# FFN of an adaLN block: batch 1's expert choice moves into PSUM, its gate logits behind the LoRA products of tile 4

**Profiler page.** The page is one execution under the profiler, slowest core; times in us unless marked ns, Lnnn a source line. Parts: engine busy times, 40 slices in busy tenths (PEclk is TensorE's granted clock), DMA queues, the critical chain, the costliest instruction groups (busy, mean ns, idle before and its releaser), DMA issues.

```text
span 451.6 us, 12339 instructions
## 1 busy us (share of the span) xinstructions
PE 430.1 (95%) x4513; PEld 310.7 (69%) x4513; DVE 360.4 (80%) x996; ACT 349.7 (77%) x643; POOL 340.6 (75%) x304
## 2 busy tenths in 40 slices
PE   8999999899999999999999999997999989999995
PEld 4557777687787887878878777886876444455554
DVE  5977888688888889888888998996966668547486
ACT  4687999879899899889989988997847374854351
POOL 5677899996699987669999986874423895474782
PEclk9998999899999999999999999999999999999999
DMA  8465335567231694524358431348110000000001
GB/s 285 152 205 199 95 95 154 142 173 166 72 118 49 188 188 139 144 54 136 79 145 183 136 83 38 118 133 150 26 25 0 1 1 1 1 1 0 25 23 49
DMA packets 57020, 44.86 MB, mean 99 GB/s; under 512 B 35768, under 2 KB 48512, under 8 KB 56960
## 3 DMA queue, kind: packets, MB, share of 16 engines
q1 hardware_dynamic: 56352, 43.41, 35.6%
q10 hardware_dynamic: 608, 0.66, 0.4%
HBM read 23.93 MB, written 11.54 MB: 79 GB/s over the span
## 4 chain that ended last, share of the span: by engine, by line
PE 66%; POOL 14%; ACT 5%; issue 5%; DVE 5%; DMA 3%; SPq 1%; ACTq 0%; DVEq 0%; POOLq 0%
PE ps L576 11%; PE ps L491 10%; PE ps L492 9%; PE ps L493 9%; PE ps L557 5%; PE ps L559 5%; PE ps L852 3%; PE ps L822 3%; PE ps L600 3%; PE ps L604 3%; PE ps L602 3%; POOL raw L1709 2%; POOL rot L1709 2%; POOL rot L1728 2%; DMA rot<-chunks 2%
## 5 line engine op out<-in xcount | busy, mean ns | idle before, releaser
L1399 DVE SCALAR_TENSOR_TENSOR pl<-ps,ph 128x512 f16<-128x512 f32 (+1 forms) x128 | 105.1, 821 | 22.7 <-ACT ph L1040 19.4
L1033 ACT ACTIVATE prob<-prob,least 128x512 f32<-128x512 f32 (+3 forms) x256 | 122.6, 554 | 0.4 <-DVE least L1391 0.4
L1391 DVE CUSTOM_DVE_ANT_0 prob<-ps,causal 128x512 f32<-128x512 f32 (+3 forms) x256 | 117.5, 484 | 5.9 <-PE ps L559 4.6
L1040 ACT ACTIVATE ph<-ps 128x512 f16<-128x512 f32 (+1 forms) x128 | 86.9, 700 | 23.8 <-PE ps L576 21.4
L576 PE MATMUL ps<-ident,prob 128*128 128x128 f32 x640 | 82.5, 275 | 0.7 <-DVE pl L1399 0.6
L557 PE MATMUL ps<-kT_h,qT 128*128 128x512 f16 (+3 forms) x256 | 76.5, 301 | 4.4 <-DVE least L1391 4.0
L576 PEld LDWEIGHTS ps<-ident,prob 128*128 128x128 f32 x640 | 69.5, 142 | 1.9 <-DVE pl L1399 1.3
L559 PE MATMUL ps<-kT_l,qT 128*128 128x512 f16 (+3 forms) x256 | 70.1, 301 | 0.0
L600 PE MATMUL ps<-vh,ph 128*128 128x65 f16 x640 | 65.6, 195 | 0.4 <-DVE pl L1399 0.4
L602 PE MATMUL ps<-vl,ph 128*128 128x64 f16 x640 | 65.6, 194 | 0.0
L604 PE MATMUL ps<-vh,pl 128*128 128x65 f16 x640 | 65.5, 194 | 0.0
(11 more groups left out here) (228 smaller groups left out, 1004.7 us busy)
## 6 DMA issues: line engine op xcount, KB each, us to landing
spill<-rot SPq DMA_DIRECT2D x20, 512.0 KB, 3.2
wst<-chunks SPq DMA_DIRECT2D x30, 256.0 KB, 4.4
qT<-spill SPq DMA_DIRECT2D x15, 512.0 KB, 3.6
kT_h<-spill SPq DMA_DIRECT2D x6, 256.0 KB, 4.0
xs<-x SPq DMA_DIRECT2D x2, 512.0 KB, 6.0
oT<-wmod SPq DMA_DIRECT2D x2, 512.0 KB, 8.8
raw<-chunks SPq DMA_DIRECT2D x4, 256.0 KB, 4.4
out<-xs SPq DMA_DIRECT2D x4, 256.0 KB, 2.1
```

Source lines behind the costliest of these rows:

```text
L1033: act.activation(prob[:, m % 2, c], prob[:, m % 2, c], ACT.Exp, bias=least[:, m % 2, qt:qt + 1], scale=-1.0).then_inc(exp_done, 1)
L1391: ins = dve.tensor_tensor_reduce(prob[:, m % 2, at:at + w], ps[:, bank, off:off + w], causal[:, S - w:S], -1.0 / HD ** 0.5, 3.0e38, ALU.ad ...
L1399: dve.scalar_tensor_tensor(out=pl[:, m % 2, c], in0=ps[:, PT_BANK:PT_BANK + 3, :].rearrange("p a b -> p (a b)")[:, c], scalar=PROB_SCALE, ...
```

**Starting point.**

| what | before |
|---|---|
| three runs | 449.06, 449.98, 451.19 us, median 449.98 |
| the profiled execution, its span | 453.38 us, 451.6 us |
| busy share of the span: TensorE, VectorE, ScalarE, GpSimd | 95%, 80%, 77%, 75% |
| 365 to 370 us: TensorE busy, granted clock | 4.11 of 5 us, 1.00 |
| 370 to 375 us: TensorE busy, granted clock | 4.01 of 5 us, 0.66 |
| 375 to 380 us: TensorE busy, granted clock | 5.00 of 5 us, 1.00 |
| 380 to 385 us: TensorE busy, granted clock | 4.28 of 5 us, 1.00 |
| 410 to 440 us: TensorE busy | 30.00 of 30 us |

**Reference program.**

```python
logits = xf @ gate_w.T                       # 8 experts
top_w, top_i = jax.lax.top_k(logits, 2)
routing = jax.nn.softmax(top_w, axis=-1)
base1, base3 = xf @ w1.T, xf @ w3.T
...
    h1 = base1 + xf @ A1.T @ B1.T * LORA_SCALE
    h3 = base3 + xf @ A3.T @ B3.T * LORA_SCALE
    act = jax.nn.silu(h1) * h3
    out = act @ w2.T + act @ A2.T @ B2.T * LORA_SCALE
    return (acc + we[:, None] * out, None)
```

**Change tried.** The rows of batch 1 are no longer kept in `hT`: ScalarE makes the float16 high part first and then writes the modulated rows back to the PSUM bank they came from, where VectorE reads them for the low part. Batch 1's logits stay in bank 6, and the intermediate values of its choice lie in bank 7; the copy of the logits to SBUF falls away. Two small VectorE operations are added: a second copy of the first maximum in PSUM, and a second making of the second choice in PSUM for the difference. TensorE takes the LoRA products of tile 4 before the gate logits. Its first `w2` products of batch 0, which write banks 6 and 7, wait for the end of the choice (`oh_d`), where they waited for the copy of the logits (`lg`).

```diff
@@ -895,9 +895,9 @@
                     if f < FT - 1:
                         if b > 0 or f > 0:
                             h_base(b, f + 1)
+                            h_lora(b, f + 1)
                             if b == 0 and f == 3:
                                 gate_logits(1)
-                            h_lora(b, f + 1)
                         if b == 0 and f == 4:
                             mask_transposes(1, (0,))
                     elif b == 0:
@@ -932,7 +932,7 @@
                     if b == 0:
                         if f == 4:
                             mask_transposes(1, (1,))
-                            pe.wait_ge(fs["lg"], 2)
+                            pe.wait_ge(fs["oh_d"], 2)
                             w2_products(0, (0,))
                             mask_transposes(1, (2,))
                             w2_products(0, (1,))
@@ -1112,10 +1112,16 @@
                     else:
                         act.wait_ge(fs["gate_mm"], 1)
                         act.wait_ge(fs["h2l"], DK)
-                    act.activation(hT[:, k, :], ps[:, bank0 + k, :], ACT.Identity, bias=modT[:, 6 + k, b:b + 1],
-                                   scale=modT[:, 8 + k, b:b + 1])
-                    act.activation(hT_h[:, b, k, :], ps[:, bank0 + k, :], ACT.Identity, bias=modT[:, 6 + k, b:b + 1],
-                                   scale=modT[:, 8 + k, b:b + 1]).then_inc(fs["h2h"], 1)
+                    def modulated(out):
+                        return act.activation(out, ps[:, bank0 + k, :], ACT.Identity, bias=modT[:, 6 + k, b:b + 1],
+                                              scale=modT[:, 8 + k, b:b + 1])
+
+                    if b == 0:
+                        modulated(hT[:, k, :])
+                        modulated(hT_h[:, b, k, :]).then_inc(fs["h2h"], 1)
+                    else:
+                        modulated(hT_h[:, b, k, :])
+                        modulated(ps[:, bank0 + k, :]).then_inc(fs["h2h"], 1)
 
             for n in range(FIRST_PERIOD, HEADS):
                 if 0 <= n + 1 < HEADS:
@@ -1468,47 +1474,67 @@
                     logits_out(0)
             W = HEADS // 8 - 1
 
-            def one(i):
-                return fsm[:, i, :, :]
-
-            def col(i):
-                return fs1[:, i, :].unsqueeze(2).broadcast_to([P, T, E])
+            def in_bank(bank, at, width=E):
+                o = ps[:, bank, at * E:at * E + T * width]
+                return o.rearrange("p (t e) -> p t e", t=T) if width > 1 else o
+
+            places = (
+                {"logits": fsm[:, 0, :, :], "masked": fsm[:, 2, :, :], "eq": fsm[:, 4, :, :], "rv": fsm[:, 5, :, :],
+                 "eq2": fsm[:, 6, :, :], "rv2": fsm[:, 7, :, :], "v1": fs1[:, 0, :], "v2": fs1[:, 1, :]},
+                {"logits": in_bank(6, 0), "masked": in_bank(7, 0), "eq": in_bank(7, T), "rv": in_bank(7, 2 * T),
+                 "eq2": in_bank(7, 3 * T), "rv2": in_bank(7, 4 * T), "v1": fs1[:, 0, :], "v2": fs1[:, 1, :], "v1 again": in_bank(7, 5 * T, 1),
+                 "again": in_bank(7, 6 * T)})
+            first_one, second_one = fsm[:, 1, :, :], fsm[:, 3, :, :]
+
+            def over_experts(v):
+                return v.unsqueeze(2).broadcast_to([P, T, E])
             revb = rev[:, :].unsqueeze(1).broadcast_to([P, T, E])
 
-            def first_max(k, logits, oh, vmax, names, scratch):
-
+            def first_max(b, logits, oh, index, names):
+
+                k, at = b + 1, places[b]
                 s_v, s_eq, s_rv, s_fi, s_oh = names
-                dve.tensor_reduce(fs1[:, vmax, :], one(logits), AX.X, ALU.max).then_inc(fs[s_v], 1)
+                dve.tensor_reduce(at[s_v], at[logits], AX.X, ALU.max).then_inc(fs[s_v], 1)
                 dve.wait_ge(fs[s_v], k)
-                dve.tensor_tensor(one(scratch), one(logits), col(vmax), ALU.is_equal).then_inc(fs[s_eq], 1)
+                dve.tensor_tensor(at[s_eq], at[logits], over_experts(at[s_v]), ALU.is_equal).then_inc(fs[s_eq], 1)
                 dve.wait_ge(fs[s_eq], k)
-                dve.tensor_tensor(one(scratch + 1), one(scratch), revb, ALU.mult).then_inc(fs[s_rv], 1)
+                dve.tensor_tensor(at[s_rv], at[s_eq], revb, ALU.mult).then_inc(fs[s_rv], 1)
                 dve.wait_ge(fs[s_rv], k)
-                dve.tensor_reduce(fs1[:, vmax + 8, :], one(scratch + 1), AX.X, ALU.max).then_inc(fs[s_fi], 1)
+                dve.tensor_reduce(fs1[:, index, :], at[s_rv], AX.X, ALU.max).then_inc(fs[s_fi], 1)
                 dve.wait_ge(fs[s_fi], k)
-                dve.tensor_tensor(one(oh), one(scratch + 1), col(vmax + 8), ALU.is_equal).then_inc(fs[s_oh], 1)
+                dve.tensor_tensor(oh, at[s_rv], over_experts(fs1[:, index, :]), ALU.is_equal).then_inc(fs[s_oh], 1)
                 dve.wait_ge(fs[s_oh], k)
 
             def first_choice(b):
-                k = b + 1
-                if b > 0:
-                    logits_out(b)
-                dve.wait_ge(fs["lg"], k)
-                first_max(k, 0, 1, 0, ("v1", "eq", "rv", "fi", "oh1"), 4)
-
-                dve.scalar_tensor_tensor(out=one(2), in0=one(1), scalar=-3.0e38, in1=one(0), op0=ALU.mult, op1=ALU.add)\
-                   .then_inc(fs["mk2"], 1)
+                k, at = b + 1, places[b]
+                if b == 0:
+                    dve.wait_ge(fs["lg"], 1)
+                else:
+                    dve.wait_ge(fs["gate_mm"], 2)
+                first_max(b, "logits", first_one, 8, ("v1", "eq", "rv", "fi", "oh1"))
+
+                dve.scalar_tensor_tensor(out=at["masked"], in0=first_one, scalar=-3.0e38, in1=at["logits"],
+                                         op0=ALU.mult, op1=ALU.add).then_inc(fs["mk2"], 1)
+                if b == 1:
+                    dve.tensor_copy(at["v1 again"], at["v1"]).then_inc(fs["v1"], 1)
                 dve.wait_ge(fs["mk2"], k)
 
             def second_choice(b):
-                k = b + 1
-                first_max(k, 2, 3, 1, ("v2", "eq2", "rv2", "fi2", "oh2"), 6)
-
-                dve.tensor_tensor(fs1[:, 3, :], fs1[:, 1, :], fs1[:, 0, :], ALU.subtract).then_inc(fs["dv"], 1)
+                at = places[b]
+                first_max(b, "masked", second_one, 9, ("v2", "eq2", "rv2", "fi2", "oh2"))
+
+                if b == 1:
+                    dve.wait_ge(fs["v1"], 3)
+                dve.tensor_tensor(fs1[:, 3, :], at["v2"], at["v1 again" if b == 1 else "v1"], ALU.subtract).then_inc(fs["dv"], 1)
 
             def choices_difference(b):
                 dve.wait_ge(fs["oh2"], b + 1)
-                dve.tensor_tensor(one(2), one(3), one(1), ALU.subtract).then_inc(fs["oh_d"], 1)
+                second = second_one
+                if b == 1:
+                    second = places[b]["again"]
+                    dve.tensor_tensor(second, places[b]["rv2"], over_experts(fs1[:, 9, :]), ALU.is_equal).then_inc(fs["oh2"], 1)
+                    dve.wait_ge(fs["oh2"], 3)
+                dve.tensor_tensor(fsm[:, 2, :, :], second, first_one, ALU.subtract).then_inc(fs["oh_d"], 1)
 
             def weights(b):
 
@@ -1552,7 +1578,7 @@
 
             def input_low(k):
                 dve.wait_ge(fs["h2h"], DK + k + 1)
-                dve.tensor_tensor(hT_l[:, 1, k, :], hT[:, k, :], hT_h[:, 1, k, :], ALU.subtract).then_inc(fs["h2l"], 1)
+                dve.tensor_tensor(hT_l[:, 1, k, :], ps[:, 6 + k, :], hT_h[:, 1, k, :], ALU.subtract).then_inc(fs["h2l"], 1)
 
             def activation_product(b, f, s):
```

**Forecast.** From 360 us on TensorE was taken to set the pace, nearly always busy until the tail. Gains of 3.4 us (logits stop and slow matmuls) and 0.8 us (choice) made 4.2 us less: 445.9 us, range 444.3 to 448.4.

**After the run.** Change in run time: -1.2%.

| what | before | after |
|---|---|---|
| median, 6 runs each | 449.52 us (448.40 to 451.19) | 444.46 us (443.76 to 447.58) |
| the profiled execution, its span | 453.38 us, 451.6 us | 443.76 us, 442.0 us |
| its mean granted clock | 0.987 | 0.997 |

The ratio is 0.9883, with a 95% interval of 0.9847 to 0.9918: 5.1 us less, between 3.7 and 6.9 us. The two spans differ by 9.6 us, but about half of that lies ahead of the changed code: ScalarE's first modulation of batch 1 starts at 365.59 us before and at 360.70 us after. The profiled execution of the kernel before took longer than any of its six timed runs.

What follows compares the result with a forecast made beforehand.

Steps and rivals of the forecast that it cites:

- the stop in front of the gate logits: TensorE, batch 1: its 1.88 us wait for two low parts goes, as LoRA products give about 1.3 us of work.
- the whole stop: TensorE's 1.88 us wait for the low parts, all counted as gain, the other engines moving with it.
- slow matmuls: TensorE behind the logits stop: about seven matmuls every 0.43 us instead of 0.22 us; 1.5 us expected to go.
- the choice, put at 0.8 us: VectorE's choice of batch 1 in PSUM: some 2 us saved per choice, about 0.4 us added; 0.8 us in the sum.
- mask waits: TensorE's mask transposes waited 0.9 us; the choice in PSUM was to take away most of that.
- PSUM operands free the small operations from GpSimd: VectorE's 128x32 choice operations, 0.19 us undisturbed and 0.93 us beside GpSimd's large ones, were expected to be freed from that.
- the way to a slower kernel: Small matmuls and a remaining wait lower the clock, w2 products stand for the choice: about 452.5 us; slower had chance 0.04.

Runs made afterwards that it cites:

- partial kernels: Four kernels each keeping some of the change's three parts, timed against the kernel before (449.09 us): 448.31, 448.88, 446.27 and 446.43 us.

**Why the direction was right and the account was not.**

The kernel got faster by 5.1 us (3.7 to 6.9 us) where 4.1 us were forecast. The main cause is the choice of batch 1 working in PSUM: with the new order (the LoRA products of tile 4 ahead of the gate logits) and the low parts read from PSUM, but the choice still in SBUF, the kernel took 448.88 us against 449.09 us before (ratio 0.9996), and its stretch from batch 1's first modulation to VectorE's last addition took 81.7 us; the choice in PSUM takes that stretch to 78.7 us, 3.0 us of the 3.7 us that the whole change takes off the stretch in an execution whose clock stays up (82.4 to 78.7 us).

The three parts need one another. Taken out of the whole change one at a time, the choice in PSUM costs 3.0 us of the stretch, the order 1.0 us and the low parts 0.7 us: together more than the 3.7 us of the change. The choice in PSUM alone was not run. An estimate from the stretch with both in PSUM but the old order (79.7 us, TensorE stood 0.92 us ahead of the logits) and the stop of 1.88 us before puts it near 80.7 us, a gain of 1.7 us, if nothing else stands.

**Right: the stop in front of the gate logits goes.** TensorE stood 1.88 us for two low parts of 2.24 us. With one operand in PSUM they take 1.27 us (0.7 us each had been forecast), they end while the LoRA products run, and the logits follow without a wait.

**Wrong: the whole stop as gain of the order and the low parts.** The forecast gave them 3.4 of its 4.2 us, 1.88 us for the stop and 1.5 us for slow matmuls behind it. With the new order alone the kernel took 448.31 us against 449.09 us, and the stretch stayed at 82.4 us, as in two further executions of the kernel before; the new order with the low parts in PSUM took 0.7 us off it. The step that failed was to take TensorE's stop as time on the path of the whole kernel, with TensorE setting the pace and all else moving along. What stood behind it was VectorE: the first choice lies in its program in front of tile 3's second activation product, and tile 5's base products need the bank which that product reads. While the LoRA products stood behind the logits, they and the products of the second pass ran beside the choice; with the clock up, the activation product already started right behind the choice (choice over at 370.16 us, product at 370.20 us, in one of the further executions). Moved ahead, the LoRA products left TensorE to wait 1.4 us for that product, where the order had saved 1.3 us.

**Mis-sized: the choice, put at 0.8 us.** The forecast expected some 2 us saved per choice, but counted the mask waits alone, 0.9 us in the profile. The first choice took 3.16 us before, from the copy of the logits to its last operation (371.79 to 374.95 us), and 1.41 us after, up to the activation product behind it (366.15 to 367.56 us); the second went from 4.7 us (378.67 to 383.36 us) to 1.6 us (370.47 to 372.10 us). With order and low parts in place, the short choice removes 1.5 us of wait for tile 3's product and 1.1 us of mask waits. The remaining 0.4 us of its 3.0 us I have not taken apart. That the choice was on the path could be read before: the chain that ended last in the kernel before, in the profile of the forecast, holds three long operations of the second choice (start, duration, link).

```profile
378.89 0.94 DVE fsm L1483
379.85 1.21 DVE fsm L1485
...
381.31 0.87 DVE fsm L1489
```

**Right: PSUM operands free the small operations from GpSimd.** Operations of 128x32 elements that took 0.86 to 1.20 us beside GpSimd's large ones take 0.19 to 0.20 us beside them now. The Trainium skill states on the page "SBUF — State Buffer", section "SBUF: two separate sides", that an operation of VectorE with two SBUF inputs and one of GpSimd that reads SBUF exclude each other: whichever starts first has the shared pair of ports for the whole instruction. The trace agrees: before, the operation that started at 373.20 us inside a GpSimd operation ended at 374.28 us, 0.05 us after it (timeline of the kernel before).

```profile
373.08 1.15 POOL L1785 TENSOR_TENSOR av_l<-av,av_h 128x512 f16<-128x512 f32 x1
373.20 1.08 DVE L1485 TENSOR_TENSOR fsm<-fsm,rev 128x32 f32<-128x32 f32 x1
```

**Wrong: the slow matmuls, put at 1.5 us.** The profiled execution had seven matmuls at 0.43 us behind the stop, a granted clock of 0.66 over 5 us. Two further executions of the same kernel had the same stop and no slow matmuls, and their stretch was only 1.0 us shorter: the path ran through the choice on VectorE, beside a part of those matmuls. The slow matmuls were no part of what the change removes in each execution.

That the forecast total came near is luck, because its errors nearly cancelled: against the stretch, the stop was 1.2 us too large (1.88 us against the 0.7 us that order and low parts gave by themselves), the slow matmuls 1.5 us too large, and the choice 2.2 us too small (0.8 us against 3.0 us).

**Not met: the way to a slower kernel,** through a lower clock behind the small matmuls and a stop of the w2 products for the end of the choice. The clock is 1.00 from 365 to 380 us, and no wait of the w2 products is in the list. The forecast gives no sum for the 452.5 us that it put on this way.

**What stays open:** 3.7 us of the stretch against a difference of the medians of 5.1 us. The interval of that difference reaches down to 3.7 us. The runs whose mean granted clock was at least 0.997, picked afterwards, have a median of 447.84 us before (9 of 29) and 444.25 us after (4 of 6), 3.6 us apart. So the rest is probably how often the clock fell in code that the change leaves alone. One such fall, between 84 and 92 us, is in two of three profiles of the kernel before and not in the one of the kernel after, but also in two of the four partial kernels; that after's six runs met it less often than before's by more than chance is not shown.

**What to carry to other kernels.**

When an in-order engine is given other work for the time of a stop, ask which result of another engine that work used to cover: here the 1.3 us that the new order alone saved came back as a 1.4 us wait for a product queued behind a 3.2 us chain of small operations. Shorten that chain first (with it short, the order was worth 1.0 us), and see in the rows what stretches it: operations on a few elements that take near 1 us beside GpSimd and 0.2 us alone are waiting, though the profile counts them as busy; one operand in PSUM ended that here. And look at the granted clock of a second execution before a slow stretch is entered as something that a change can give back.

**What the runs showed of the hardware that was not expected.**

The granted clock behind the same stop is not the same in each execution. Behind the stop of 1.86 to 1.90 us before the gate logits, the matmuls came every 0.43 us (the 1.2 GHz level) in one execution of the kernel before and every 0.22 us (2.4 GHz) in two. Behind a stop between 84 and 92 us it was 1.00 in one execution of the kernel before and 0.79 on average in two. All eight profiles of this case, of kernels that are the same in that stretch, have there one stop of TensorE, of 2.17 or 2.18 us; the granted clock is 1.00 in four of them and 0.79 in four. In the profiles of the partial kernels, stops of 0.6 and 0.9 us ahead of the logits were followed by no fall.

VectorE's wait for GpSimd appears as a longer operation, not as idle time before it: after the change, the same product of two SBUF operands on 128x512 elements is listed with 0.69 us where it started 0.11 us ahead of GpSimd's operation (which then took 1.60 us) and with 0.94 us where GpSimd's had started first, all of it as busy. The first of the two, from the timeline of the kernel after:

```profile
369.86 0.69 DVE L1603 TENSOR_TENSOR av<-pr,maskT 128x512 f32<-128x512 f32 x1
...
369.97 1.60 POOL L1811 TENSOR_TENSOR av_l<-av,av_h 128x512 f16<-128x512 f32 x1 [1.29 <-ACT av_h L1180]
```
